# Turned contexts of layer one kept in device memory and reloaded by layer two

**Profiler page.** How to read it: one execution, slowest core, us unless ns; L and a number is a source line. 1 busy time by engine, 2 the same in 40 slices (tenths; PEclk the granted TensorE clock), 3 DMA queues, 4 the chain that set the end, 5 groups by cost and what they waited for, 6 DMA issues and landing times.

```text
span 910.9 us, 22474 instructions
## 1 busy us (share of the span) xinstructions
PE 874.7 (96%) x8583; PEld 637.3 (70%) x8583; DVE 629.8 (69%) x1626; ACT 448.8 (49%) x943; POOL 86.7 (10%) x73
## 2 busy tenths in 40 slices
PE   6899999999999999999999999999999999979997
PEld 5567666767668988988898866666666676546554
DVE  4778888878872443233333577888788887569997
ACT  3357666757554221111121337666666665566664
POOL 1011110010100000000000100100100100023332
PEclk9899999999998999999999999999999999989999
DMA  6786777767666434444443457467655454000001
GB/s 158 138 186 148 160 162 153 150 145 158 147 167 172 168 134 161 153 139 143 169 152 110 80 112 144 85 122 162 144 113 111 85 104 84 2 1 0 19 19 36
DMA packets 106712, 109.22 MB, mean 120 GB/s; under 512 B 22735, under 2 KB 98059, under 8 KB 106507
## 3 DMA queue, kind: packets, MB, share of 16 engines
q1 hardware_dynamic: 103291, 105.84, 48.8%
q10 hardware_dynamic: 3316, 1.95, 0.8%
HBM read 60.32 MB, written 1.64 MB: 68 GB/s over the span
## 4 chain that ended last, share of the span: by engine, by line
PE 75%; DVE 14%; issue 5%; DMA 3%; ACT 2%; SPq 0%; POOL 0%; DVEq 0%; ACTq 0%
PE st_ps L977 12%; PE rows_ps L883 9%; PE o_ps L914 8%; PE st_ps L899 7%; PE st_ps L962 6%; PE rows_ps L962 6%; PE st_ps L767 5%; PE st_ps L771 4%; DVE rowmax L1353 3%; PE o_ps L825 3%; PE a_ps L833 3%; DMA stack<-mT 2%; PE a_ps L866 2%; PE a_ps L837 2%; DVE expert_w L1625 2%
## 5 line engine op out<-in xcount | busy, mean ns | idle before, releaser
L1353 DVE TENSOR_REDUCE rowmax<-rows_ps 100x1 f32<-100x361 f32 x512 | 247.6, 525 | 46.6 <-PE rows_ps L883 46.3
L576 ACT ACTIVATE probs<-st_ps 128x400 f32<-128x400 f32 (+1 forms) x384 | 165.1, 511 | 101.5 <-PE st_ps L899 101.1
L883 PE MATMUL rows_ps<-stack 96*128 96x361 bf16 x512 | 129.5, 324 | 6.1 <-DMA stack<-parts 3.5
L493 POOL TENSOR_TENSOR parts<-krest,parts 128x722 bf16<-128x722 f32 x32 | 48.7, 1522 | 708.7 <-ACT parts L549 509.9
L977 PE MATMUL st_ps<-expert_w,stack 128*100 x512 | 116.0, 379 | 0.0
L899 PE MATMUL st_ps<-stack 99*128 99x100 bf16 x1536 | 96.0, 210 | 5.7 <-DMA stack<-mT 3.9
L899 PEld LDWEIGHTS st_ps<-stack 99*128 99x128 bf16 x1536 | 83.2, 99 | 24.4 <-ACT probs L576 6.4
L977 PEld LDWEIGHTS st_ps<-expert_w,stack 128*100 128x100 f32 x512 | 83.0, 167 | 22.5 <-issue 0.5
L649 ACT ACTIVATE stack<-stack 128x800 f32<-128x800 f32 x32 | 27.9, 871 | 143.1 <-DVE stack L1422 143.1
L883 PEld LDWEIGHTS rows_ps<-stack 96*128 96x128 bf16 x512 | 41.7, 99 | 78.0 <-issue 39.6
L914 PE MATMUL o_ps<-probs,v 128*32 128x100 f32 (+1 forms) x3072 | 90.3, 254 | 0.0
(11 more groups left out here) (174 smaller groups left out, 1326.1 us busy)
## 6 DMA issues: line engine op xcount, KB each, us to landing
stack<-parts SPq DMA_DIRECT2D x256, 172.9 KB, 4.5
stack<-in_e_w SPq DMA_DIRECT2D x21, 1024.0 KB, 5.0
parts<-in_e_w SPq DMA_DIRECT2D x11, 1024.0 KB, 5.2
expert_w<-in_e_w SPq DMA_DIRECT2D x16, 512.0 KB, 4.2
context<-in_ctx SPq DMA_DIRECT2D x32, 192.0 KB, 3.6
context<-in_ctx SPq DMA_DIRECT2D x32, 78.8 KB, 3.0
context<-in_ctx SPq DMA_DIRECT2D x32, 64.0 KB, 2.4
expert_w<-in_f_w SPq DMA_DIRECT2D x2, 1024.0 KB, 7.0
```

Source lines behind the costliest of these rows:

```text
L493: pool.tensor_tensor(parts[n % 2][:, 5, :, S:SW], krest[:], parts[n % 2][:, 3, :, S:SW], ALU.subtract)\
L576: act.activation(probs[c % P_BUFS][0:rows, kt, :], st_ps[0:rows, kt, 0:CHUNK * S], ACT.Exp, scale=SCALE).then_inc(exp_done, 1)
L883: pe.matmul(rows_ps[:, j, 0:SC], stack[r][0:SROWS, of_head(h, 0, 128)], stack[r][0:SROWS, of_head(h, S, SC)], start=True, stop=True).then_ ...
L1353: dve.tensor_reduce(rowmax[:, h:h + 1], rows_ps[0:S, j, 0:SC], AX.X, ALU.max)\
```

**Starting point.**

| what | value |
|---|---|
| time, median of 3 | 912.9 us |
| the profiled execution: its time, its span | 912.83 us, 910.9 us |
| granted TensorE clock, mean | 0.986 of full speed |
| busy PE, VectorE, ScalarE, GpSimd | 96%, 69%, 49%, 10% |
| the chain that ended last: PE, VectorE, issue, DMA, ScalarE | 75%, 14%, 5%, 3%, 2% |
| transposes of the context in the whole kernel | 192 (96 at each of L809 and L815) |
| TensorE's waits for a DMA between 40 and 300 us | one of 1.9 us, for the row maxima (mT) |
| DMA traffic | 109.22 MB, mean 120 GB/s |

**Reference program.**

```python
x = x + tanh(g_xattn[0]) * xattn0(layernorm(x), ctx, mask, Wq, Wkv)     # 16 heads of 16
x = x + tanh(g_ffn[0]) * moe_ffn(layernorm(x))                         # 8 experts, top 2 for each batch
x = x + tanh(g_xattn[1]) * xattn1(layernorm(x), ctx, w_q, w_k, w_v, w_o, biases)
x = x + tanh(g_ffn[1]) * pwl_gelu_ffn(layernorm(x))
# in both attentions: k = ctx @ w_k, v = ctx @ w_v
```

**Patch.** A buffer in device memory, `kept`, takes each turned context of the first layer: the sync queue stores ctxT (128 x 722 f32, 370 KB) before it fills the stack. The second layer has no `turn_context` and no `read_ctxT`, and does not load the plain context; it loads the turned one by a single DMA into a ring of three buffers, the third of which lies in the context buffer that has become free. `project_k` takes over the waits that `turn_context` had for a_ps. The first three are loaded during the expert stage, the others one in each step.

```diff
@@ -91,7 +91,9 @@
         context = sb("context", [128, 2, 3, CW])
+        kept = nc.dram_tensor("turned_contexts", (B, 128, 2, SC), F32).ap()
         ctxT = [sb(f"ctxT{p}", [128, 2, SC]) for p in range(2)]
+        ctxT.append(context[:].rearrange("p a t c -> p (a t c)")[:, 0:2 * SC].rearrange("p (g k) -> p g k", g=2))
         xn = sb("xn", [S, C])
@@ -222,6 +224,8 @@
         ctx_in = [sem(f"context_in{p}") for p in range(2)]
+        kept_out = [sem(f"context_kept{p}") for p in range(2)]
+        kept_in = [sem(f"turned_context_in{i}") for i in range(3)]
         later_in = sem("layer1_in")
@@ -314,6 +318,9 @@
+        def turned_context(n):
+            return ctxT[n % 2] if n < B else ctxT[(n - B + 2) % 3]
+
         def layer_of(n):
@@ -385,9 +392,23 @@
                 def next_context(n):
-                    if n + 2 < LAYERS * B:
+                    if n + 2 < B:
                         sp.wait_ge(cT_ps, 2 * (n + 1))
                         load_context(n + 2)
+
+                def keep_context(n):
+                    sp.wait_ge(cT_made, 2 * (n + 1))
+                    sp.dma_start(kept[n, :, :, :], ctxT[n % 2][:]).then_inc(kept_out[n % 2], 16)
+
+                def load_kept(n):
+                    i = (n - B) % 3
+                    if n < B + 3:
+                        sp.wait_ge(v_ps, 3 * B)
+                        sp.wait_ge(kept_out[0], 16 * B // 2)
+                        sp.wait_ge(kept_out[1], 16 * B // 2)
+                    else:
+                        sp.wait_ge(v_ps, 3 * (n - 2))
+                    sp.dma_start(turned_context(n)[:], kept[n - B, :, :, :]).then_inc(kept_in[i], 16)
@@ -425,6 +446,7 @@
                     if project:
+                        keep_context(b + AHEAD)
                         fill(b + AHEAD)
@@ -453,17 +475,20 @@
                     load_w1(k)
+                    if k == 12:
+                        for n in range(B, B + 3):
+                            load_kept(n)
                 for b in range(B - AHEAD, B):
-                    next_context(b + AHEAD)
                     fill(b + AHEAD)
...
                     project, rows, attend, finish = stages(1, b)
+                    if b + AHEAD + 1 < 2 * B:
+                        load_kept(b + AHEAD + 1)
                     if project:
-                        next_context(b + AHEAD)
                         fill(b + AHEAD)
@@ -524,6 +549,8 @@
                 def read_ctxT(n):
+                    if n >= 2:
+                        act.wait_ge(kept_out[n % 2], 16 * (n // 2))
                     act.wait_ge(cT_ps, 2 * n + 1)
@@ -614,7 +641,7 @@
                         act.activation(logits[0][:], o_ps[0:SIZE[0], 0:E], ACT.Copy).then_inc(logits_read, 1)
-                    if project:
+                    if project and layer == 0:
                         read_ctxT(n)
@@ -686,13 +713,11 @@
                 read_xnT(B)
-                read_ctxT(B)
                 gelu(29)
...
                 read_xnT(B + 1)
-                read_ctxT(B + 1)
                 gelu(31)
@@ -761,14 +786,15 @@
                             pe.wait_ge(exp_done, EXP * (n - 1) - 3 + kt + 1)
-                    pe.wait_ge(cT_made, 2 * (n + 1))
+                    if n < B:
+                        pe.wait_ge(cT_made, 2 * (n + 1))
                     for kt in tiles:
                         rows = KEYS[kt]
-                        pe.matmul(st_ps[0:rows, kt, 0:C], ctxT[n % 2][:, 0, kt * KSTEP:kt * KSTEP + rows], wv[:, 0, :],
+                        pe.matmul(st_ps[0:rows, kt, 0:C], turned_context(n)[:, 0, kt * KSTEP:kt * KSTEP + rows], wv[:, 0, :],
                                   start=True, stop=False)
...
                         rows, half = KEYS[kt], slice(kt % 2 * LO, (kt % 2 + 1) * LO)
-                        pe.matmul(st_ps[0:rows, kt, 0:C], ctxT[n % 2][half, 1, kt * KSTEP:kt * KSTEP + rows],
+                        pe.matmul(st_ps[0:rows, kt, 0:C], turned_context(n)[half, 1, kt * KSTEP:kt * KSTEP + rows],
                                   wv[half, 1, :], start=False, stop=True).then_inc(v_ps, 1)
@@ -803,8 +829,6 @@
                         pe.wait_ge(o_made, max(base_of(n), f))
-                    if n == B:
-                        pe.wait_ge(xg_read, 2 * 3)
                     for kt, rows in enumerate(KEYS):
@@ -827,14 +851,22 @@
                 def project_k(n, part):
-                    pe.wait_ge(cT_made, 2 * n + 2)
+                    if n < B:
+                        pe.wait_ge(cT_made, 2 * n + 2)
+                    elif part == 0:
+                        pe.wait_ge(kept_in[(n - B) % 3], 16 * ((n - B) // 3 + 1))
+                        pe.wait_ge(krest_made, n)
+                        pe.wait_ge(o_made, max(B, n - AHEAD - 2))
+                        pe.wait_ge(mT_made, max(B, n - AHEAD))
+                        if n == B:
+                            pe.wait_ge(xg_read, 2 * 3)
                     for g in range(G):
                         if part == 0:
-                            pe.matmul(a_ps[:, g, 0:SC], wk[:, 0, g * 128:(g + 1) * 128], ctxT[n % 2][:, 0, :],
+                            pe.matmul(a_ps[:, g, 0:SC], wk[:, 0, g * 128:(g + 1) * 128], turned_context(n)[:, 0, :],
                                       start=True, stop=False)
...
                             half = slice(g * LO, (g + 1) * LO)
-                            pe.matmul(a_ps[:, g, 0:SC], wk[half, 1, g * 128:(g + 1) * 128], ctxT[n % 2][half, 1, :],
+                            pe.matmul(a_ps[:, g, 0:SC], wk[half, 1, g * 128:(g + 1) * 128], turned_context(n)[half, 1, :],
                                       start=False, stop=True).then_inc(k_ps, 1)
@@ -1064,7 +1096,8 @@
                     if project:
-                        turn_context(n)
+                        if layer == 0:
+                            turn_context(n)
                         if s == 13 and layer == 0:
@@ -1176,10 +1209,8 @@
                         turn_xn(B)
-                        turn_context(B)
                     if k == 29:
                         turn_xn(B + 1)
-                        turn_context(B + 1)
                 for b in range(B, 2 * B + 1):
```

**Outcome.** Change in run time: -0.7%.

| | before | after |
|---|---|---|
| time, median (lowest to highest) | 912.84 us (911.84 to 917.42), 10 runs | 906.24 us (903.80 to 913.21), 10 runs |
| ratio after to before, 95% interval | | 0.993 (0.9909 to 0.995) |
| profiled execution: time, span, granted clock | 912.83, 910.9 us, 0.986 | 913.21, 911.4 us, 0.981 |

The change brings 6.6 us between the medians. The ten runs after spread over 9.4 us, and the profiled execution is the slowest of them: it ends no earlier than the one before. So its span tells nothing of the gain, but its stages do.

A forecast was written before the change was run, and what follows sets the result against it. The prediction took TensorE to set the pace in the second attention, busy 99.4 of 100 us. From 912.9 us it took 8.4 for the transposes and added 0.5 for later row maxima: 905.0 us, range 902.3 to 910.5.

The forecast's parts named there:

- The size of the gain in a step: Second-layer steps: removing six transposes saves 0.62 us in seven steps and 0.40 us in the seven bound by VectorE.
- VectorE's gap of 0.40 us: Behind the transposes, VectorE had waited only 0.40 us for the query projection; once gone, its work sets the step.
- The split into two halves: Of 14 steps, about half are bound by VectorE and gain 0.40 us each, the others 0.62 us each.
- late row maxima: First layer: row maxima that land later because of the stores were charged 0.5 us in all.
- The first step of the second layer: Batch 16 to 17: one of the 14 steps inside which transposes go, with a gain of 0.62 us.
- The expert stage: Two batches turned in the expert stage: removing their transposes saves 2 x 0.62 us.
- The charge for the stores: First layer: a 370 KB store in each step gains nothing and costs 0.5 us in all.
- DMA share of 0.83: First layer: the stores raise the DMA engines' busy share from 0.73 to about 0.83, 1.7 us in a step.
- Slack of a step for the stack's fills: First layer: fills of the stack have about a step of slack, so only 0.5 us is charged in all.
- The way to the other side: Stores hold back row maxima or fills: TensorE waits 0.7 us more in 16 first-layer steps, 915.7 us; chance of slower 0.07.

**Why the prediction came out right, and where its steps missed.**

**The main cause.** The kernel got faster, 912.84 to 906.24 us where 905.0 was forecast (range 902.3 to 910.5), because TensorE no longer turns 16 contexts while it sets the pace. With only the transposes put back, on a constant tile and with nobody reading them, the kernel took 913.37 us, 7.1 us more than the changed one and as much as the kernel before (913.54 us beside these runs; ratio 1.0, 0.9981 to 1.002). Its second-layer steps took 16.53 and 17.33 us again, in place of 16.03 to 16.27 and 16.82. That run keeps the stores, the single loads and ScalarE's freed copies: these three together are worth nothing that the runs resolve, and how they cancel was not taken apart.

**The size of the gain in a step.** The forecast took 0.62 us of transposes in each of 14 steps and passed on 0.62 in half of them and 0.40 in the others, as VectorE had only 0.40 us of idle time at the projected queries. The first of the 14, from batch 16 to 17, is told below. The other 13, batches 17 to 29, got shorter by 0.27 to 0.62 us, 0.46 us on average, 5.93 us in all; only one reached 0.62, and most gained 0.45 to 0.51. The direction of that argument was right. Where no transfer was late, a step went from 16.53 to 16.03 us: 0.12 of the 0.62 us were lost. VectorE's gap of 0.40 us became none, its row maxima freed a bank later than TensorE was ready to write it (0.11 us), and the keys behind took 0.07 us more, for which no cause was found. The split into two halves was not seen; it only has an average, 0.51 us, that came close.

**What the forecast left out in the second layer.** It charged late row maxima to the first layer alone. In fact they come late in the second as well: their 9.4 KB land 4.4 to 4.6 us after issue, and TensorE, without the transposes, is at the first score block sooner. In the steps of batches 17 to 23 and 29 the time from a step's start to that block fell from about 7.20 us to 6.74 where the maxima were in time, and to 6.84 to 7.08 where they were not. A delay of up to about 0.1 us was made good behind the block; beyond that the step took up to 16.27 us in place of 16.03. This cost about 0.4 us in all in batches 19 to 23, less than what VectorE's row maxima and the keys withheld.

**The first step of the second layer.** Forecast a gain of 0.62 us, measured a loss of 0.94 (17.15 to 18.09 us). The transposes had covered ScalarE's copy of the normalized input, for which TensorE now waits 0.40 us, and the clock stood at half for 6.8 us in place of 3.4, which is 1.7 us of work more. All five traces without the transposes show 18.02 to 18.09 us here and 6.8 us at half clock; the kernel before shows 17.15 us and the same kernel with only the stores added 17.11 us, both with 3.4 us at half clock; with the transposes put back it was 15.87 us and no fall.

**The expert stage.** Forecast 2 x 0.62 = 1.24 us; measured 227.48 - 226.22 = 1.26 us, and 227.49 us with the transposes put back. This term held.

**The charge for the stores.** Forecast 0.5 us, with a DMA share of 0.83. The share came to 0.80, and the steady steps of 14.96 to 14.97 us did not change by 0.01 us. Slack of a step for the stack's fills was right there, but not where the pipeline fills up: from batch 0 to batch 3 the six traces with stores took 50.23 to 51.62 us, the two without 49.81 and 50.13. Stores added to the kernel before made it slower by 1.0 to 5.1 us (916.20 us, ratio 1.0034); stores taken from the changed kernel made no difference that the runs resolve (906.32 us, ratio to the kernel before 0.9905, 0.987 to 0.9941, beside 0.993 for the change). So 0.5 us was likely too low, and its right size stays open.

**The end of the first layer.** The forecast did not see it. The row maxima of batch 14 and the first 1 MB of expert weights are issued there within half a microsecond in most traces. Of the eight traces, four had the maxima ahead by 0.39 us or more, and TensorE did not wait for them; in the other four they were issued at most 0.05 us ahead, or behind, and it waited 1.95 to 4.12 us. In the changed kernel's trace it waited 3.58 us and the clock fell to 1.2 GHz twice, and this stretch took 5.2 us more than before. It is a race and no fixed cost: the kernel with the transposes put back is the same program up to this point, and its trace had the maxima 0.48 us ahead and no such wait. Each of the four traces with the wait is the slowest or second slowest of its kernel's runs. But how much of the spread the race makes is not shown. With the load of expert weights held until the maxima had landed no run of six was above 908.6 us, where the changed kernel had three of ten above 911, which six runs are too few to tell from chance; its median was 907.24 us, no lower. With the maxima held until the stack had landed four of ten were above 911, and the order still was not fixed. The changed kernel's ten times follow the mean granted clock (0.990 at 903.8 us, 0.981 at 913.2; correlation -0.91): 0.009 of 911 us are 8.2 of the 9.4 us between them. Yet the clock also falls elsewhere for different times, between 800 and 830 us for 3.4 to 13.7 us in the eight traces, where these two transfers are long past. That the stores bring the race about is ruled out, as without any of them a trace showed the same wait (3.71 us). Whether the loads of contexts 16 and 17, which no longer run in the last steps of the first layer, make the late order more frequent was not tried alone.

**Right sum, partly by luck.** The stages that the change touches give 5.93 + 1.26 - 0.94 = 6.25 us in the two traces, where 8.4 less 0.5 us was forecast. The mechanism and the two terms for the steps and the expert stage carry that sum; the loss at the first step and the late maxima in the second layer were at nothing in it, and the range had room for them.

**The way to the other side.** The forecast's strongest rival was that the stores hold TensorE up by 0.7 us in each first-layer step, which would have ended at 915.7 us. It did not come: no steady step of that layer grew.

**What to carry to other kernels.**

Work taken off a pacing engine pays until it meets the next bound, so look both at the second busiest engine, whose results free the buffers that the pacing engine writes, and at transfers that land just in time behind it: here 0.50 of 0.62 us were left by the first, and 0.46 on average with the second. Ask also what the removed work had covered, as the transposes covered ScalarE's copy in the first step of the second layer. A small transfer that an engine will wait for should be ordered ahead of a large prefetch by a semaphore and not by luck; where the order flips by 0.2 us, a wait of 3.6 us and a fall of the clock may follow, though the ordering alone did not lower the median here. And work that stands between two waits may be hidden for free: the second half of the key projection costs nothing behind the first score block and 0.8 us ahead of it.

**What the runs showed of the hardware.**

- A 9.4 KB transfer issued 0.2 us behind a 1 MB load on another queue held its reader until 7.3 us after its issue; issued 0.4 us ahead of that load, it was there within 3.6 us (263.51 - 259.92). In steps of the second layer it took 4.4 to 4.6 us where it was late.
- The granted clock fell to 0.50 for 3.4, 6.8 or 10.2 us at a time. The same two waits of TensorE at the first layer's end (1.04 and 1.9 us) were followed by 6.8 us at half clock in the kernel before and by none with the transposes put back.
- Six f32 transposes of 128 columns, back to back among other matmuls, cost 0.62 us, 0.10 us each, where the rows give each a length of 0.27 us: lengths of pipelined matmuls overlap, and starts are to be subtracted.
